# Order strings of the kernel's plan, an item of its own for products made ahead, and the last output in four transfers

### What does this kernel compute?

```python
x = x + 0.5 * ffn(layernorm(x))        # x: 2048 x 256, float32
x = x + attention(layernorm(x))        # 16 heads of 16, causal
x = x + 0.5 * ffn(layernorm(x))        # the same weights as the first

ffn(y):       gate = y @ Wg.T; up = y @ Wu.T          # 2048 hidden units, 4-bit weights, a scale per 32
              return (gelu_tanh(gate) * up) @ Wd.T
attention(y): q, k, v = heads(y @ w_project.T)
              p = softmax(causal(q @ k.T / sqrt(16)))
              return heads_joined(p @ v) @ w_out.T
```

### What does the change do?

It has three parts. The taking up of the raw products becomes an item of its own ("resume"), which stands in the list ahead of the first letter of feed-forward stretches 3, 4, 5 and 6. Ten of the eleven order strings are replaced; these counts of letters differ (before to after):

| stretch | ffn 1 | ffn 2 | att 0 | ffn 3 | att 1 | ffn 4 | att 2 | ffn 5 | att 3 |
|---|---|---|---|---|---|---|---|---|---|
| m | 23 to 24 | 48 to 51 | 20 to 17 | 41 to 38 | 42 to 44 | 38 to 41 | 60 to 56 | 32 to 28 | 48 to 53 |
| s | | | | | | | | 5 to 4 | 123 to 124 |

The strings of feed-forward 3 to 6 begin with an f, before and after, but for the new one of feed-forward 3, which begins with n, a normalisation. The output of the last chunk leaves in four transfers of 128 KB, each behind the residual of its 128 rows, where one of 512 KB followed the last residual. The diff, of the strings those of feed-forward 3, attention 2, feed-forward 5 and attention 3:

```diff
         PLAN = (
...
-            ("fmffnccffcfccmfccfmfccfccfctffmmfqqfmfmmfmfnvfmmfmmffmmfmfmmffmmtffmfmmffmmfmfmmfmmffmfmmfsm"
-             "mfsmfmsfmsmfmm"),
...
-            ("mpsmspssmmmpmsspmssmpmsspmssmpmssmpsmspsmspssmsppsmssmpssmpsmspsmspsmspsmspsmspsmspsmspsmsps"
-             "smsmspmspsmspsmspmspsmsmspmmsspsmmspsmpssmpmspssmessmpssmppmsesmpssmesmspmspsmspsmesmspsmems"
-             "spmspsmsessmpmssppppm"),
-            ("fccffcfccfccfmmffmmffmmffccfcfmmfffmmmffccfmnfmmfffmmffmtfffmmffmmfmmfffsmmffmsmfsmmffmmsffs"
-             "m"),
-            ("sspmssmpmsspmspmsspmspsmspmspsmspsmspsmspsmmspssmmspsspsmssppmsspsmspsmsmspmssmmspsmspsmspsm"
-             "spsmspsmspmssmpmsspspmsspsmssssmpsmsppsmspmsspspsmspsmspsmsmspsmspsmpssmpsmspsmmspspssmessps"
-             "psspspsesspsessespsspspspsspsesspspsspsspssesspspsspssppp"),
...
+            ("nfccfffcfmcffmmmfmfmmfcfmmfccfcfcfccfctfmfmqqfnvmffmmffmmffmmmftffmfffmmfmfmfmmfmmfmfmsmfsmm"
+             "fmfmmsfsmmf"),
...
+            ("sspssmmpssmpsmpmsspmspsmspmsmsmspmsspsmsssmpsmsppsmspmssmpsmspsmpmsspmssmpmsspmspmssemsspsms"
+             "spsmppsmsesmspsmspsmspmssppssmmesmpssmpsmpssmpsmsessmpsmspmpsmspsmsesmspspmsspmsemsspmspmssm"
+             "pmsspmspsmssmsppp"),
+            "fmmfffmmffmmffccfcfccfmfcfccffmmffmmffccfmccnffmffmmffmtfffmmffffmmffmmsfmmsffmmsffmsmff",
+            ("smpssmesmspsmpssmpmspsmspsmsmspsmspsmspmspsmspsmpsmspsmssssmmspsppsmmspsmspsmspsmspsmpsmspsm"
+             "msmspsmspmspmsspmssmpssmpsmsmspsmspssmsppmsspsmspmssesmspsmpsmspsmsmspsmspsmsmspsmspsmspsspm"
+             "msspsspsspsppssesspspsspsspspssespssesspspssesspspsspspsspssppp"),
...
         )
@@ -280,6 +279,8 @@
                 if stretch == "ffn":
                     queues["f"] = iter([(kind, k, n) for n in range(ahead(k), NT) for kind in ("gate", "up")] +
                                        [("down", k, (m, part)) for m in range(TPC) for part in range(4)])
+                    if ahead(k):
+                        order.append(("resume", k, None, None))
                 for letter in plan:
                     kind, n, u = next(queues[letter])
                     at = None
@@ -405,20 +406,23 @@
                     sp.dma_start(dst.rearrange("r (k q) -> r k q", q=P),
                                  m_rows[16 * a:16 * a + 16, n % 2, :]).then_inc(s_mdma[n % 2], 16)
 
-            def store(c):
-                sp.wait_ge(s_resid, 1 + TPC * (NCH + c + 1))
-                sp.dma_start(out[0, CT * c:CT * (c + 1), :].rearrange("(n p) d -> p n d", p=P),
-                             xres[:, TPC * D * c:TPC * D * (c + 1)].rearrange("p (n d) -> p n d", d=D))\
-                  .then_inc(s_store, 16)
+            def store(c, tiles):
+
+                a, b = TPC * c + tiles[0], TPC * c + tiles[-1] + 1
+                sp.wait_ge(s_resid, 1 + TPC * NCH + b)
+                sp.dma_start(out[0, P * a:P * b, :].rearrange("(n p) d -> p n d", p=P),
+                             xres[:, D * a:D * b].rearrange("p (n d) -> p n d", d=D)).then_inc(s_store, 16)
 
             for kind, n, u, at in order:
                 if kind == "v":
                     spread(n)
                 elif kind == "rows":
                     load_maxima(n)
+                elif kind == "down" and n == 2 * NCH - 1 and u[1] == 3:
+                    store(n - NCH, [u[0]])
                 elif kind == "down" and n >= NCH and u == (TPC - 1, 3):
-                    store(n - NCH)
-            sp.wait_ge(s_store, 16 * NCH)
+                    store(n - NCH, range(TPC))
+            sp.wait_ge(s_store, 16 * (NCH - 1 + TPC))
 
 
         def normalise(pool, own, job, chunk):
@@ -535,7 +539,7 @@
                         last = pool.affine_select(out=piece, in_=piece, compare_op=ALU.is_ge, fill=0.0, base=EDGE * k,
                                                   pattern=[[0, 2], [1, EDGE]], channel_multiplier=-1)
                     last.then_inc(s_causal, 1)
-                elif kind == "gate" and u and u == ahead(n):
+                elif kind == "resume":
                     for k in range(HOST):
                         low(n, k, 0)
                 elif kind == "up":
@@ -652,16 +656,16 @@
                                    ps[:, 512 * b:512 * b + 1024].rearrange("p (a k q) -> p a k q", a=2, q=EDGE)[:, :, 0:w // EDGE, :],
                                    ACT.Exp, scale=EXP_SCALE).then_inc(s_p, 1)
                     pair += 1
+                elif kind == "resume":
+                    for e in range(HOST):
+                        act.wait_ge(s_slot_read, place["early gate", n * NT + e])
+                        act.activation(gelu_ring[:, e, :], gelu_ring[:, e, :], ACT.Gelu_apprx_tanh,
+                                       scale=gelu_in[:, 0:1]).then_inc(s_gelu, 1)
+                    act.wait_ge(s_pv, values_of[n])
+                    for e in range(HOST - 1):
+                        high(n, e)
                 elif kind == "gate":
                     k = n * NT + u
-                    if u and u == ahead(n):
-                        for e in range(HOST):
-                            act.wait_ge(s_slot_read, place["early gate", n * NT + e])
-                            act.activation(gelu_ring[:, e, :], gelu_ring[:, e, :], ACT.Gelu_apprx_tanh,
-                                           scale=gelu_in[:, 0:1]).then_inc(s_gelu, 1)
-                        act.wait_ge(s_pv, values_of[n])
-                        for e in range(HOST - 1):
-                            high(n, e)
                     act.wait_ge(s_gate, products_of(n, u))
                     act.wait_ge(s_prod, n * NT + 1 if u < 3 else k - 1)
                     act.activation(gelu_ring[:, u % 3, :], bank(u % 2), ACT.Gelu_apprx_tanh,
```

More of the change, by code:

```diff
@@ L226, in macaron_block @@
         PLAN = (
[L227 to L230, removed]
-            ("fmffnccffcfccmfccfmfccfccfctffmmfqqfmfmmfmfnvfmmfmmffmmfmfmmffmmtffmfmmffmmfmfmmfmmffmfmmfsm"
-             "mfsmfmsfmsmfmm"),
-            ("ssspsmsmspmsspsmmpsspmmsssmpmsppssmpmssmmssmpmsspmspmssmpmsssmspmsppsmsmssmpsmspmspmsspsmpss"
-             "mesmmspppssmesmpsmsesmpmsspmsemspmssessmpsmpppme"),
@@ L235, in macaron_block @@
-            ("fmmnffcffccfccfccfccfmcfccfmtffmmffmmfmmffmmfmfmmqqnvffmmfmmffmmfmtfffmmffmmfmfmmfmmffsmmffm"
-             "msffmmsfmsfs"),
-            ("mpsmspssmmmpmsspmssmpmsspmssmpmssmpsmspsmspssmsppsmssmpssmpsmspsmspsmspsmspsmspsmspsmspsmsps"
-             "smsmspmspsmspsmspmspsmsmspmmsspsmmspsmpssmpmspssmessmpssmppmsesmpssmesmspmspsmspsmesmspsmems"
-             "spmspsmsessmpmssppppm"),
-            ("fccffcfccfccfmmffmmffmmffccfcfmmfffmmmffccfmnfmmfffmmffmtfffmmffmmfmmfffsmmffmsmfsmmffmmsffs"
-             "m"),
@@ L242, in macaron_block @@
-            ("sspmssmpmsspmspmsspmspsmspmspsmspsmspsmspsmmspssmmspsspsmssppmsspsmspsmsmspmssmmspsmspsmspsm"
-             "spsmspsmspmssmpmsspspmsspsmssssmpsmsppsmspmsspspsmspsmspsmsmspsmspsmpssmpsmspsmmspspssmessps"
-             "psspspsesspsessespsspspspsspsesspspsspsspssesspspsspssppp"),
-            "fffffffcffccfccfccfcfffffccfccnfffffffftffffffffffffffff",
+            "nffffftfffqqfvffffffffnffffffffmmfmmfffmmffmmmftffffmfmmfmmfmmffmmfmfffmfmmfmmf",
+            ("nmmffffmmmftffmqqvfffnffmmfmmfmmffmmmfffmfmmffmmfmmffmmfmmffmmfmfmmffmmtffmfmmffmmfmmffmmfmf"
+             "mmsfsmmffmmsffmsmf"),
@@ new lines, in macaron_block @@
+            "semsspmsspppsmsemsspmssmessmpsmppsmsessmpmsspmssppmessmessmpmsspmpp",
+            ("nfccfffcfmcffmmmfmfmmfcfmmfccfcfcfccfctfmfmqqfnvmffmmffmmffmmmftffmfffmmfmfmfmmfmmfmfmsmfsmm"
+             "fmfmmsfsmmf"),
+            ("smpsmpmsspmssmpmsspmssmmspssmsppsmessmpmsmsmspmsspmssmpssmpsmssmpsmppssmessmpmssmpsmspsmpssm"
+             "essmppssmppssmmepmssmesmpsmsesmspmmssmpmsspmsspmpp"),
+            ("fmmffncffccfcmfcfcmfmfccfmmfccfcmfmmffmmfmfctfmmfqqnvfmffmmffmmftffffmmfmmfmfmmffmmsfmmfmfsm"
+             "mfsmfmmsfmfmsmm"),
@@ L246, in macaron_block @@
+            "fcfffccffcffffcfffcfccfffccfccnfffffffftffffffffffffffff",
             "ffffffffffffffffffffffffffffffffffffffffffffffff",
```

### Where does the old version spend its time?

One profiled execution on the slowest core, in us unless ns is written; L12 is line 12 of the kernel. 1 busy time (PEld: TensorE's weight loads), 2 busy tenths in 40 slices (PEclk: granted clock), 3 DMA queues, 4 the chain that ended last, 5 costly groups with the idle time before them and its releaser, 6 DMA issues.

```text
span 929.5 us, 16127 instructions
## 1 busy us (share of the span) xinstructions
PE 903.3 (97%) x6259; PEld 399.0 (43%) x6259; DVE 633.9 (68%) x1042; ACT 473.2 (51%) x640; POOL 297.0 (32%) x510
## 2 busy tenths in 40 slices
PE   6999999999999999899999999999999999999998
PEld 5556445554534454223545322244532222355444
DVE  7994346667798788888887878788777661262221
ACT  3652342133265331777332699763259998831340
POOL 4767352234145240132522012143301101432240
PEclk9999999999999999999999999999999999999999
DMA  8000060051000060000015000000000000000000
GB/s 280 1 1 1 1 114 1 1 99 17 1 2 1 1 114 1 2 1 2 1 46 69 25 1 2 2 1 1 1 24 2 1 1 2 1 1 1 24 1 23
DMA packets 19771, 20.24 MB, mean 22 GB/s; under 512 B 3056, under 2 KB 18416, under 8 KB 19696
## 3 DMA queue, kind: packets, MB, share of 16 engines
q1 hardware_dynamic: 18048, 17.76, 8.7%
q10 hardware_dynamic: 1648, 1.44, 0.5%
HBM read 12.78 MB, written 6.29 MB: 21 GB/s over the span
## 4 chain that ended last, share of the span: by engine, by line
PE 88%; DVE 5%; ACT 3%; issue 2%; POOL 1%; DMA 0%; ACTq 0%; DVEq 0%; POOLq 0%
PE ps L1040 13%; PE ps L1069 12%; PE ps L1249 12%; PE ps L1042 12%; PE ps L1041 12%; PE ps L1202 7%; PE ps L1230 7%; PE ps L1070 6%; ACT inter L651 3%; PE ps L1027 1%; PE ps L1173 1%; DVE sg L972 1%; PE ps L1214 1%; PE ps L1153 1%; DVE oT L746 1%
## 5 line engine op out<-in xcount | busy, mean ns | idle before, releaser
L651 ACT ACTIVATE inter<-ps 128x1024 f32<-128x1024 f32 (+3 forms) x320 | 266.7, 897 | 124.1 <-PE ps L1230 121.9
L975 DVE TENSOR_REDUCE sg<-ps 128x2 f32<-128x1024 f32 (+3 forms) x213 | 212.6, 1030 | 32.9 <-PE ps L1214 16.3
L525 POOL TENSOR_TENSOR inter<-wreg,inter 128x512 f16<-128x512 f32 x112 | 130.2, 1169 | 211.6 <-ACT inter L630 211.4
L667 ACT ACTIVATE wreg<-ps,gelu_in 128x512 f32<-128x512 f32 x100 | 68.7, 687 | 228.5 <-PE ps L1042 228.5
L535 POOL TENSOR_SCALAR_AFFINE_SELECT inter<-inter 128x128 f32<-128x128 f32 x256 | 67.3, 293 | 331.1 <-ACT inter L651 330.9
L1069 PE MATMUL ps<-wd,inter 128*128 128x512 f16 x512 | 169.7, 380 | 0.0
L972 DVE TENSOR_REDUCE sg<-ps 128x1 f32<-128x512 f32 (+3 forms) x214 | 125.9, 635 | 36.2 <-PE ps L1202 25.5
L1249 PE MATMUL ps<-inter,v 128*17 128x512 f32 (+3 forms) x1280 | 145.3, 533 | 0.2
L1070 PE MATMUL ps<-wd,inter 128*128 128x256 f16 x512 | 139.6, 273 | 0.0
L838 DVE SCALAR_TENSOR_TENSOR wreg<-ps,kappa,wreg 128x512 f32<-128x512 f32 x116 | 86.6, 746 | 69.2 <-PE ps L1042 64.7
L1230 PE MATMUL ps<-qreg,kreg 50*128 50x512 f16 (+3 forms) x640 | 104.7, 350 | 6.6 <-ACT inter L651 3.9
(11 more groups left out here) (137 smaller groups left out, 891.1 us busy)
## 6 DMA issues: line engine op xcount, KB each, us to landing
qk_split<-oT SPq DMA_DIRECT2D x4, 1024.0 KB, 4.1
kreg<-qk_split SPq DMA_DIRECT2D x24, 128.0 KB, 4.5
qreg<-qk_split SPq DMA_DIRECT2D x24, 128.0 KB, 7.4
out_x<-xres SPq DMA_DIRECT2D x4, 512.0 KB, 3.0
xres<-in_L_attn_x SPq DMA_DIRECT2D x3, 512.0 KB, 8.8
kreg<-in_L_ffn_gate_W_packed SPq DMA_DIRECT2D x4, 256.0 KB, 5.6
kreg<-in_L_ffn_up_W_packed ACTq DMA_DIRECT2D x4, 256.0 KB, 7.0
kreg<-in_L_ffn_down_W_packed SPq DMA_DIRECT2D x1, 1024.0 KB, 9.8
```

What stands on the lines that cost most here:

```text
L525: pool.tensor_tensor(inter[:, 1, u, :], prod_ring[:, u % 3, :], inter[:, 0, u, :], ALU.subtract).then_inc(s_inter, 1)
L651: act.activation(p_slot(pair)[:, :, 0:w // EDGE, :], ps[:, 512 * b:512 * b + 1024].rearrange("p (a k q) -> p a k q", a=2, q=EDGE)[:, :, 0: ...
L975: dve.tensor_reduce(m_part[:, r, part, col:col + 9:8], both[:, :, 0:width], AX.X, ALU.max).then_inc(s_slot_read, 1)
```

### How fast was the old version?

| | |
|---|---|
| time, median of 3 (lowest to highest) | 931.19 us (930.82 to 931.37) |
| the profiled execution: its time, its span in the profile | 931.21 us, 929.5 us |
| busy share of the span: TensorE, VectorE, ScalarE, GpSimd | 97%, 68%, 51%, 32% |
| TensorE's share of the chain that ended last | 88% (VectorE 5%, ScalarE 3%) |
| products for the maxima (L1202): count, busy | 640, 104.6 us |
| exponentials on ScalarE (L651): count, mean | 320, 897 ns |
| last residual on VectorE (L849) begins, lasts | 925.61 us, 0.48 us |
| the last output's transfer (L410) is issued at | 926.12 us |

### Did it help?

Change in run time: -0.45%.

The changed kernel takes 926.92 us (926.77 to 927.58), the kernel before 931.16 us: ratio 0.9955, 95% interval 0.9944 to 0.9965, or 4.2 us less. The forecast was 929.0 us, in a range of 926.2 to 931.6; the measured time lies near the low end of that range.

The account below looks back on a forecast made before the run. The prediction took TensorE to bound the kernel where the change acts. From 931.2 us it took 0.8 us for the last output and 1.4 us for the strings, giving 929.0 us, range 926.2 to 931.6.

Parts of the forecast that it names:

- The last output: End of kernel: storing 512 KB in four parts leaves 128 KB behind the last residual, 2.2 us instead of 3.0, saving 0.8 us.
- The strings: Attention stretches: better spacing of scores, maxima and values within a stretch gains an estimated 1.4 us.
- 7.5 us of two waits of TensorE: Attention stretches: TensorE's longest waits, 3.9 us for exponentials of ScalarE and 3.6 us for maxima reduced by VectorE.
- by amount nearly cancels: Attention stretches: 1.6 us of maxima enters the last one's 4.3 us of idle, 1.3 us of it leaves the third.
- The separate item for the raw products: Changes the position in one stretch only; TensorE hardly idles in feed-forward stretches, so it gains nothing.
- The way to a slower kernel: Last attention stretch: another exponential pair and fuller VectorE queue cause new waits of 3 us or more, about 933.4 us; slower 0.15.

### Why was the prediction right, and where it was too small?

The forecast was 2.2 us less, the kernel became 4.2 us faster: the direction and the sources of the gain were right, and both terms of the sum, 0.8 us for the last output and 1.4 us for the order strings, were too small.

The main cause, outright: the new order strings let the attention stretches, in which TensorE waits for ScalarE and VectorE, hold more of TensorE's work in nearly the same time, and so take that work out of the feed-forward stretches, in which the profile shows TensorE almost without idle time (1.04 of 468.6 us before). With the span cut where TensorE's own work changes, the six feed-forward stretches became 3.19 us shorter and the four attention stretches 0.28 us longer; in the latter TensorE's idle time fell from 12.43 to 9.17 us. With the strings and the separate item for the raw products, the output left in one transfer, the kernel took 928.44 us instead of 931.45, 3.0 us less; with the four transfers alone 930.26 us, 1.2 us less. The two add up to the measured 4.2 us.

**The last output** was forecast to save 0.8 us, by a straight line between a 512 KB transfer (3.0 us) and a 64 KB transfer (2.1 us) to 2.2 us for 128 KB. The mechanism is right, the term was mis-sized: 128 KB landed in 1.7 us, and the time behind the last matmul fell by 1.26 us, from 4.44 to 3.18. The 64 KB row was the wrong neighbour: it is a load of scales at the kernel's start, in packets of under 512 B, with several more transfers issued before it lands, while the store at the end goes in packets of 512 B to 2 KB and runs alone. Which of these differences costs the time was not tried. The Trainium skill, page "DMA: Bandwidth & Descriptors", section "Anatomy of one DMA — SWDGE (gpsimd) path", gives about 2.0 us fixed and 436 KB for each us after that, so an estimate of 2.3 us for 128 KB and 3.2 for 512 KB; these transfers are issued by SyncE, another path than that section's, and were measured below it, at 1.7 and 3.0 us.

**The strings** were forecast to gain 1.4 us by better spacing, an estimate, out of 7.5 us of two waits of TensorE; they gave 3.0. The direction was right: TensorE's waits for exponentials fell from 3.9 to 2.8 us and the longest group of those for maxima from 3.6 to 1.9, together 2.8 us, twice the 1.4. The step that failed is that moving work between stretches "by amount nearly cancels". It set five letters m (a maxima item, two products for the row maxima) that enter the last attention stretch against four that leave the third, as though each letter belonged to the stretch of its string. Two things are wrong with that count. Of the 352 letters m, 320 stand for products; the others only negate the maxima or turn them into rows, and one of the four that leave is such a one. And in TensorE's own order, letters behind a feed-forward stretch's last product or behind an attention stretch's last weighted values already belong to the next stretch. Counted so, attention 2 loses no maxima (55 items in both kernels), and four items go from feed-forward 5, which became 1.15 us shorter (0.29 us an item), into attention 3, which became 0.19 us longer. With the old strings put back from attention 2 on, both returned to their old lengths and the kernel took 929.59 us instead of 928.44.

In the same way one early product (a gate or up product of the next feed-forward stretch, 1.3 us) more lies inside attention 0 and inside attention 1. These stretches changed by -0.28 us (attention 0 also gave up one maxima item) and +0.28 us, while the feed-forward stretches behind them, which also lost two maxima items and one, fell by 1.98 and 1.82 us. With the new string of attention 1 alone the kernel took 930.21 us, 1.2 us less. Not all was gain: the first two feed-forward stretches took over three maxima items and became 1.76 us longer. In all, the attention stretches took in two early products and four maxima items, an estimate of 3.9 us at 1.3 and 0.33 us, where the count by letters had left 0.3 us.

Amount alone doesn't make the gain: with the new order of attention 1 but its early products at the old places, that stretch holds the same 40 maxima items and six early products as with the whole new string, and took 68.42 us instead of 61.95. How the rest of the 3.0 us divides between amount and spacing no run separates; the four items in attention 3 came with a new order of that stretch.

**Why that string packs better** is settled only in part. With the old order of scores and maxima and the early products moved to their new places, the kernel took 937.5 us; with the new order and the early products at the old places 936.7 us, against 930.2 with both and 931.45 with neither. So order and places work only together, and the same six products can fill idle time or cost 6 us. In the two bad mixtures attention 1 took 68.4 us instead of 61.95. That a product of 1.3 us on TensorE there meets a moment in which ScalarE or VectorE runs out of work is argued from TensorE's longer waits for both, and was not tried by itself. A rival stands beside it: in an attention stretch the kernel gives the maxima items and the early products their PSUM banks in turn from the same three, two to an item and one to a product. So a moved product shifts the banks of all items behind it, and with them whether VectorE reads an item in one instruction or in two: by the kernel's order 66 instructions for 38 items in the old string and 62 with the products moved, 68 for 40 in the new string and 65 with the products at the old places. No run moves a product without this shift.

**The separate item for the raw products** was forecast to do nothing. With the old strings it leaves every engine's instructions in the old order, since those strings begin with a feed-forward product. In the one new string that doesn't, that of feed-forward 3, the profile shows TensorE busy 82.56 of 82.63 us, so there is next to nothing that it could have won there; whether the new string would lose time without the item was not tried.

**The way to a slower kernel**, more exponentials and a fuller VectorE in the last attention stretch, did not come. The additional exponentials were none: the pair that the letters show as new stood behind the last product of feed-forward 5 before, so the stretch holds 125 instructions of ScalarE in both kernels, and its busy time rose by 0.37 us. VectorE's rose by 4.2 us, and the stretch grew by only 0.19 us, with four maxima items more in it.

### What carries over to other kernels?

Where one in-order engine is full in some stretches and waits in others, work moved into a waiting stretch is worth its whole length in the full one and may cost almost nothing where it arrives; find the borders in that engine's own order of instructions, not in the source that lists them. Filler is good only beside the work that it must not hold up: here the same items at other places cost 6 us. And price a last transfer by one of its own kind: the same direction and packet size, with as little beside it.

### What did the runs show of the hardware?

Between matmuls of full products a maxima item takes TensorE longer than one such matmul. In feed-forward 5 of the kernel before (start, length, matmul), two items (four matmuls, in one row) between products:

```profile
636.96 0.38 PE L1041 MATMUL ps<-xT,wu 128*128 128x512 f16 x1
637.18 0.38 PE L1042 MATMUL ps<-xT,wu 128*128 128x512 f16 x1
637.49 0.60 PE L1202 MATMUL ps<-kreg,qreg 48*128 48x512 f16 x4
638.03 0.39 PE L1040 MATMUL ps<-xT,wg 128*128 128x512 f16 x1
```

The products' matmuls follow one another at 0.22 us; from the last of them to the first maxima it is 0.31 us. From product to product over the two items it is 0.85 us, so they add 0.63 us, 0.31 us an item. The Trainium skill, page "TensorEngine Tiling (Array Packing)", section "Key Properties", states that a change of the tiling mode drains TensorE; the longer step where matmuls of 128 rows give way to those of 48 rows agrees with it, by about 0.09 us here. That a drain is what takes this time, no row shows.

Behind the first chunk the traces repeat closely: stretches with the same string and the same neighbours agree within 0.02 us in different kernels (attention 2 takes 91.29 to 91.30 us with its old string). The first chunk, which loads and decodes the weights, took between 95.5 and 96.2 us without any change to it. So a change that acts behind it is read to a tenth of a us from the stretches, where the whole time scatters by more than half a us.
